# Raw rows normalised inside the experts, biases added by TensorE, routing moved closer to the softmax, and v evicted by two engines in the second layer

## The edit

- `stream` rows grow from 128 to 134 values, and take over the routing fields of `norm_x`, which is gone: token number, first expert, two weights, and, new, the reciprocal root and minus mean times that root. The raw rows are scattered.
- The experts' ScalarE normalises each 128x128 block of rows after its load (scale and bias from the row's last two values), three steps ahead; TensorE's transpose waits for it.
- The router's logits are taken from raw rows. Its weights have their column means taken off in setup, and `take` multiplies the logits by the reciprocal root.
- The bias rows go in as one more bfloat16 matmul of the v projection (first layer) and of the output map (second layer), from three-part splits made in setup. GpSimd's bias additions are gone.
- In the first layer, logits and ranks use the bank of the transposes instead of the projections' bank, the weights are split in steps 0 to 7 (two a step) instead of 2 to 17, and a quad's scatter starts one step earlier. In the second layer, it starts two iterations earlier, for its first half, and one for its second.
- In the second layer, ScalarE evicts two of the four 32-partition parts of v, VectorE the other two.
- The second layer reads `kept` into a buffer of its own, and combine writes its sums into one of its own.

```diff
-ROW = D + 4
+ROW = D + 6
...
-    k.stream = sb("stream", [P, TILES, D])
+    k.stream = sb("stream", [P, TILES, ROW])
...
-    k.rows = sb("rows", [P, 2, D])
+    k.offset = [sb("offset_a", [P, D], BF16), sb("offset_b", [P, D], BF16)]
...
+            dve.wait_ge(summed, 1)
+            nc.vector.tensor_tensor(k.wr[:, :], wr[:, :], psE[:, 0:EXPERTS], ALU.subtract)
             dve.wait_ge(bias_folded, 1)
-            nc.vector.tensor_tensor(k.rows[:, 1, :], k.rows[:, 1, :], psB[:, P:2 * P], ALU.add)
+            nc.vector.tensor_tensor(rows[:, 1, :], rows[:, 1, :], psB[:, P:2 * P], ALU.add).then_inc(parted, 1)
+
+            dve.wait_ge(parted, 1)
...
+            for layer, offset in enumerate(k.offset):
+                for j in range(3):
+                    nc.vector.tensor_copy(offset[32 * j:32 * j + 1, :], part[32 * j:32 * j + 1, j, layer, :])
...
             def root2(c):
                 u = c % 2
                 pool.wait_ge(moments2, c + 1)
-                nc.gpsimd.tensor_scalar(rstd2[u][:, :], mom2[u][:, :, 1], EPS, None, ALU.add).then_inc(part_rooted2, 1)
-                pool.wait_ge(part_rooted2, c + 1)
-                nc.gpsimd.tensor_tensor(rstd2[u][:, :], rstd2[u][:, :], k.const[:, C_ROOT:C_TOKEN].to_broadcast([P, BATCH]),
-                                        ALU.pow).then_inc(rooted2, 1)
-
-            def bias_values(c):
-                pool.wait_ge(normed, c + 1)
-                tile = k.stream[:, c * BATCH:(c + 1) * BATCH, :]
-                nc.gpsimd.tensor_tensor(tile, tile, k.rows[:, 0, :].unsqueeze(1).to_broadcast([P, BATCH, D]), ALU.add)\
-                    .then_inc(based, 1)
+                rows = k.stream[:, c * BATCH:(c + 1) * BATCH, :]
+                nc.gpsimd.tensor_scalar(root_in2[u][:, 0, :], mom2[u][:, :, 1], EPS, None, ALU.add)
+                nc.gpsimd.tensor_scalar(root_in2[u][:, 1, :], mom2[u][:, :, 0], -1.0, None, ALU.mult).then_inc(part_rooted2, 1)
+                pool.wait_ge(part_rooted2, 2 * c + 1)
+                nc.gpsimd.tensor_tensor(rows[:, :, D + 4], root_in2[u][:, 0, :], k.const[:, C_ROOT:C_TOKEN].to_broadcast([P, BATCH]),
+                                        ALU.pow).then_inc(part_rooted2, 1)
+                pool.wait_ge(part_rooted2, 2 * c + 2)
+                nc.gpsimd.tensor_tensor(rows[:, :, D + 5], root_in2[u][:, 1, :], rows[:, :, D + 4], ALU.mult).then_inc(rooted2, 1)
             def residual(p):
...
-                                            norm_x[:, t, :], None).then_inc(sent, 16)
+                                            k.stream[:, t, :], None).then_inc(sent, 16)
             for p in range(-4, 2 * QUADS + 6):
                 c = p // 2
+                if p % 2 == 0 and 0 <= c - 2 < QUADS:
+                    root2(c - 2)
                 if 0 <= p - 2 < PAIRS:
                     residual(p - 2)
-                if p % 2 == 0:
-                    for t in range((c - 3) * BATCH, (c - 3) * BATCH + 2):
+                if p % 2:
+                    for t in range((c - 2) * BATCH, (c - 2) * BATCH + 2):
+                        if 0 <= t < TILES:
+                            dispatch(t)
+                else:
+                    for t in range((c - 3) * BATCH + 2, (c - 3) * BATCH + 4):
                         if 0 <= t < TILES:
                             dispatch(t)
                     if 0 <= c + 2 < QUADS:
                         root1(c + 2)
-                else:
-                    if 0 <= c + 2 < QUADS:
-                        bias_values(c + 2)
-                    for t in range((c - 3) * BATCH + 2, (c - 3) * BATCH + 4):
-                        if 0 <= t < TILES:
-                            dispatch(t)
-                    if 0 <= c - 1 < QUADS:
-                        root2(c - 1)
-                if 0 <= p - 2 < 2 * EXPERTS:
-                    weight_low(p - 2)
+                if 0 <= p < EXPERTS:
+                    weight_low(2 * p)
+                    weight_low(2 * p + 1)
...
             def project_v(c):
-                if c >= 3:
-                    pe.wait_ge(taken, c - 2)
-                else:
-                    pe.wait_ge(q_out, c + 1)
+                pe.wait_ge(q_out, c + 1)
+                for cls in range(2):
+                    nc.tensor.matmul(psX[BLK * cls:BLK * (cls + 1), :], k.ones[:, 0:BLK],
+                                     k.offset[0][:, cls * 64:(cls + 1) * 64].unsqueeze(1).to_broadcast([P, 2 * BATCH, 64]),
+                                     start=True, stop=False, tile_position=(0, BLK * cls))
                 for tb in range(2 * BATCH):
                     for cls in range(2):
                         last = nc.tensor.matmul(
                             psX[BLK * cls:BLK * (cls + 1), tb * 64:(tb + 1) * 64], xT[c % 2][:, tb * BLK:(tb + 1) * BLK],
-                            k.wv[0][:, cls * 64:(cls + 1) * 64], start=True, stop=True, tile_position=(0, BLK * cls))
+                            k.wv[0][:, cls * 64:(cls + 1) * 64], start=False, stop=tb == 2 * BATCH - 1, tile_position=(0, BLK * cls))
                 last.then_inc(v_ready, 1)
...
             def turn_x2(c):
-                pe.wait_ge(normed2, c + 1)
-                pe.wait_ge(flat_copied, min(8 * (c + 2) + 3, 4 * PAIRS))
-                for t in range(BATCH):
-                    last = nc.tensor.transpose(psP[0][:, t * P:(t + 1) * P], norm_x[:, c * BATCH + t, 0:D], k.ident)
+                pe.wait_ge(summed, 2 * c + 2)
+                pe.wait_ge(flat_copied, min(8 * (c + 2), 4 * PAIRS))
+                if c == QUADS - 1:
+                    pe.wait_ge(spotted, c)
+                for t in range(BATCH):
+                    last = nc.tensor.transpose(psP[1][:, t * P:(t + 1) * P], k.stream[:, c * BATCH + t, 0:D], k.ident)
                 last.then_inc(turned2, 1)
             def route_logits(c):
                 pe.wait_ge(copied2, c + 1)
-                if c + 3 < QUADS:
-                    pe.wait_ge(q_out, c + 4)
-                elif c >= 1:
-                    pe.wait_ge(spotted, c)
-                for t in range(BATCH):
-                    last = nc.tensor.matmul(psX[:, t * EXPERTS:(t + 1) * EXPERTS], x2T[:, t * P:(t + 1) * P], k.wr[:, :],
+                for t in range(BATCH):
+                    last = nc.tensor.matmul(psP[1][:, t * EXPERTS:(t + 1) * EXPERTS], x2T[:, t * P:(t + 1) * P], k.wr[:, :],
                                             start=True, stop=True)
                 last.then_inc(logits, 1)
@@ -522,9 +545,8 @@
                 u = c % 2
                 pe.wait_ge(picked, c + 1)
-                if c + 3 < QUADS:
-                    pe.wait_ge(v_out, c + 4)
-                out = psX[:, 0:BATCH * EXPERTS].rearrange("p (t e) -> p t e", e=EXPERTS)
+                pe.wait_ge(flat_copied, min(8 * (c + 2) + 4, 4 * PAIRS))
+                out = psP[1][:, 0:BATCH * EXPERTS].rearrange("p (t e) -> p t e", e=EXPERTS)
...
+                if gp == 0 and w == 1 and c >= 2:
                     if p % 2 == 0:
-                        pe.wait_ge(copied, min(c + 2, QUADS))
-                    elif c >= 2:
-                        pe.wait_ge(copied2, c - 1)
+                        pe.wait_ge(taken, c - 1)
+                    else:
+                        pe.wait_ge(spotted, c - 1)
...
-                if even and 0 <= c - 3 < QUADS:
-                    route_ranks(c - 3)
                 if behind:
                     mixing(p - 1)
+                if even and 0 <= c - 2 < QUADS:
+                    route_logits(c - 2)
                 if even and 0 <= c + 1 < QUADS:
                     project_k(c + 1)
-                if not even and 0 <= c - 2 < QUADS:
-                    route_logits(c - 2)
                 if here:
                     turn(p, 0, 0)
                     turn(p, 0, 1)
@@ -623,9 +644,11 @@
                     turn(p, 1, 0)
                     turn(p, 1, 1)
                 if even and 0 <= c - 2 < QUADS:
-                    turn_x2(c - 2)
+                    route_ranks(c - 2)
                 if not even and 0 <= c + 2 < QUADS:
                     turn_x(c + 2)
+                if not even and 0 <= c - 1 < QUADS:
+                    turn_x2(c - 1)
...
-            def normalise2(c):
-                dve.wait_ge(rooted2, c + 1)
-                for t in range(BATCH):
-                    last = nc.vector.tensor_scalar(norm_x[:, c * BATCH + t, 0:D], k.stream[:, c * BATCH + t, :],
-                                                   mom2[c % 2][:, t, 0:1], rstd2[c % 2][:, t:t + 1], ALU.subtract, ALU.mult)
-                last.then_inc(normed2, 1)
...
+            def take(c):
+
+                dve.wait_ge(logits, c + 1)
+                dve.wait_ge(rooted2, c + 1)
+                scale = k.stream[:, c * BATCH:(c + 1) * BATCH, D + 4:D + 5]
+                nc.vector.tensor_tensor(logit[:, :, :], psP[1][:, 0:BATCH * EXPERTS].rearrange("p (t e) -> p t e", e=EXPERTS),
```

(173 more changed lines are left out.)

215 lines of the change are left out of this document (110 added, 105 removed).

## The computation

```python
def _layernorm(x, axis=-1, eps=1e-05):
    m = jnp.mean(x, axis=axis, keepdims=True)
    v = jnp.var(x, axis=axis, keepdims=True)
    return (x - m) / jnp.sqrt(v + eps)

def _L0_attn_a_ref(x, Wq, bq, Wk, bk, Wv, bv):      # 16 heads, blocks of 64
    v = (x @ Wv + bv).reshape(B, nb, bs, H, d)      # q and k alike
    scores = jnp.einsum('bnihd,bnjhd->bnhij', q, k) * scale
    attn = jax.nn.softmax(scores, axis=-1)
    return jnp.einsum('bnhij,bnjhd->bnihd', attn, v).reshape(B, S, D)

def _L0_attn_b_ref(x, w_tor, b_tor, in_proj_w, in_proj_b, out_w, out_b):
    xt = x @ w_tor.T + b_tor
    q, k, v = jnp.split(xt @ in_proj_w.T + in_proj_b, 3, axis=-1)
    scores = jnp.einsum('bhqd,bhkd->bhqk', q * scale, k) + bias
    o = jnp.einsum('bhqk,bhkd->bhqd', jax.nn.softmax(scores, axis=-1), v)
    return o.transpose(2, 0, 1, 3).reshape(S, B, E) @ out_w.T + out_b

def _L0_ffn_ref(x, Wr, Wg, Wu, Wd):                 # 8 experts, 2 for each token
    top_vals, top_idx = jax.lax.top_k(flat_x @ Wr, TOP_K)
    rw = jax.nn.softmax(top_vals, axis=-1)
    h = jax.nn.silu(flat_x @ Wg[e]) * (flat_x @ Wu[e])
    eo = (h @ Wd[e]) * DEPTH_SCALE                  # weighted by rw and added up

x = x + _L0_attn_a_ref(_layernorm(x), ...)
x = x + _L0_ffn_ref(_layernorm(x), ...)
x = x + _L0_attn_b_ref(_layernorm(x), ...)
x = x + _L0_ffn_ref(_layernorm(x), ...)
```

## Baseline

| | us |
|---|---|
| median of 3 runs | 1034.59 |
| lowest, highest | 1024.11, 1037.85 |
| profiled execution, its own time | 1031.89 |
| its span in the trace | 1030.1 |
| busy in the span: TensorE / VectorE / ScalarE / GpSimd | 747.7 / 516.8 / 474.4 / 396.1 |
| scatter of the first layer, GpSimd, 64 instructions | 63.6 |
| scatter of the second layer, GpSimd, 64 instructions | 62.3 |

### Its profile

How to read it: one execution, slowest core, us unless ns; L and a number is a source line. 1 busy time by engine, 2 the same in 40 slices (tenths; PEclk the granted TensorE clock), 3 DMA queues, 4 the chain that set the end, 5 groups by cost and what they waited for, 6 DMA issues and landing times. The chain is left out here.

```text
span 1030.1 us, 26881 instructions
## 1 busy us (share of the span) xinstructions
PE 747.7 (73%) x8764; PEld 609.3 (59%) x8765; DVE 516.8 (50%) x1810; ACT 474.4 (46%) x876; POOL 396.1 (38%) x458
## 2 busy tenths in 40 slices
PE   1698778774079999999247888764204999999950
PEld 0365545553068888888224676653203888888840
DVE  3467655565236555555144465434312555555524
ACT  0688655542045555555037987521002555555520
POOL 1233654556513333333322144356871333333320
PEclk9999886865579999999757999866556999999985
DMA  6002211221111111111151000000121111111107
GB/s 198 1 12 70 67 33 58 68 63 35 61 36 47 47 48 47 47 49 41 43 158 39 24 4 4 19 28 32 34 69 34 49 48 47 47 47 47 47 24 245
DMA packets 54046, 54.51 MB, mean 53 GB/s; under 512 B 8273, under 2 KB 43473, under 8 KB 53969
## 3 DMA queue, kind: packets, MB, share of 16 engines
q1 hardware_dynamic: 42608, 32.19, 11.2%
q0 software_dynamic: 8704, 18.11, 5.5%
q10 hardware_dynamic: 2656, 3.15, 0.9%
HBM read 29.51 MB, written 23.90 MB: 52 GB/s over the span
## 5 line engine op out<-in xcount | busy, mean ns | idle before, releaser
L1581 POOL DMA_INDIRECT expert_out<-moe_a_out,moe_a_place x72 | 69.2, 961 | 154.8 <-DVE moe_a_out L1716 154.8
L1581 POOL DMA_INDIRECT expert_out<-moe_b_out,moe_b_place x72 | 69.1, 960 | 152.8 <-DVE moe_b_out L1716 152.8
L1613 PE MATMUL wide<-wgu,moe_a_hi 128*128 x288 | 97.6, 420 | 0.6 <-DVE moe_a_lo L1688 0.6
L1613 PE MATMUL wide<-wgu,moe_b_hi 128*128 x288 | 96.7, 417 | 0.4 <-issue 0.4
L441 POOL DMA_INDIRECT routed<-la_norm_x,la_place x64 | 63.6, 994 | 37.4 <-issue 19.3
L1629 PE MATMUL wide<-wd,moe_b_hidT 128*128 x576 | 76.4, 276 | 1.0 <-DVE moe_b_out L1716 0.7
L1629 PE MATMUL wide<-wd,moe_a_hidT 128*128 x576 | 76.3, 275 | 1.0 <-DVE moe_a_out L1716 0.7
L1669 ACT ACTIVATE moe_a_glow<-wide 128x512 f32<-128x512 f32 x72 | 43.1, 598 | 70.4 <-PE wide L1613 70.3
L1669 ACT ACTIVATE moe_b_glow<-wide 128x512 f32<-128x512 f32 x72 | 43.1, 598 | 69.6 <-PE wide L1613 69.5
L1629 PEld LDWEIGHTS wide<-wd,moe_b_hidT 128*128 128x128 f32 x576 | 70.0, 192 | 1.6 <-issue 1.6
L1629 PEld LDWEIGHTS wide<-wd,moe_a_hidT 128*128 128x128 f32 x576 | 70.0, 192 | 1.4 <-issue 1.4
(11 more groups left out here) (257 smaller groups left out, 1726.3 us busy)
## 6 DMA issues: line engine op xcount, KB each, us to landing
moe_a_rows<-routed SPq DMA_DIRECT2D x72, 66.0 KB
moe_b_rows<-routed SPq DMA_DIRECT2D x72, 66.0 KB
lb_outs<-expert_out SPq DMA_DIRECT2D x8, 512.0 KB
la_stage<-in_wg SPq DMA_DIRECT2D x8, 256.0 KB, 2.6
la_stage<-in_wu SPq DMA_DIRECT2D x8, 256.0 KB, 2.7
wd<-in_wd SPq DMA_DIRECT2D x8, 256.0 KB, 3.3
kept<-stream SPq DMA_DIRECT2D x8, 256.0 KB
stream<-kept SPq DMA_DIRECT2D x8, 256.0 KB
```

What stands on the lines that cost most here:

```text
L1581: pool.indirect_dma_start(d.expert[:, :], bass.IndirectOffsetOnAxis(ap=place[s % 4][:, 0:1], axis=0), out[u][:, :], None).then_inc(stored[ ...
L1613: last = nc.tensor.matmul(ps[u][:, :], x[u][:, :], w(j, part), start=i == 0, stop=i == 2)
```

## On the chip

Slower: a run takes 10.1% more time than it did.

The changed kernel takes 1130.08 us (median of 10 runs, 1128.37 to 1131.34); the kernel before takes 1028.31 us in the same comparison. The ratio is 1.1012, with a 95% interval of 1.0982 to 1.1042: slower by 10%. Ratios and their intervals leave out executions that ran over 1.5% above the fastest of the same kernel, so they differ a little from the ratio of the medians. The profiled execution spans 1128.5 us.

A forecast was written before the change was run, and what follows sets the result against it. GpSimd was taken to pace the second layer's second half, with ScalarE nearly full earlier. Terms of -30, -7, -8 and some -10 us, less small costs, summed to about -50 us: 984 us, range 962 to 1008.

The forecast's parts named there:

- The first layer's loop gains some 10 us, though new waits may eat that: First layer's loop, no full engine: fewer waits on the projections' bank give some -10 us; transposes' routing waits can eat that.
- GpSimd sets the pace of the second layer's later half, and ScalarE is nearly full before that, so relief of either is gain: Second layer: GpSimd takes 14.82 us a quad in the second half, 3.18 removable; ScalarE is nearly full early.
- The split of v takes some 7 us away: Second layer: two 0.63 us evictions leave ScalarE for each of 8 quads, up to -10 us, counted as -7.
- The second layer's end gets about 30 us shorter, since GpSimd no longer writes normalised rows and starts its scatters earlier: Second layer's end: some 16 scatters (about 20 us) move under the softmax, three normalisations (9.5 us) leave: about -30 us.
- The first layer's end gets about 8 us shorter: First layer's end: four scatters (5 us) and two weight splits of about 1.27 us leave the tail: -8 us.
- The experts lose about 1 us each, and the bias matmuls and setup 3 us: Experts: normalisation of about 0.5 us a step fits on ScalarE, +1 us a stage; setup and bias matmuls add some 3.
- The strongest way to a slower kernel is ScalarE waiting for row loads in the experts: Experts: 0.5 us on each of 144 steps, +72 us, ending at 1057 us; slower by over 2% had chance 0.03.

## Afterwards

### Why the prediction was wrong

The prediction was 984 us, faster by 4%; measured were 1130.08 us against 1028.31, slower by 10% (ratio 1.1012, interval 1.0982 to 1.1042).

**The main cause.** The change also moved small steps of VectorE ahead of the softmax reductions in its queue, and those steps wait for TensorE. Most of all the divide, which reads the attention's output after mixing, ScalarE's copy and TensorE's transposes: it now belongs to the pair (first layer) or half quad (second layer) whose output TensorE is only about to make, where before it mostly came up when that output was there. VectorE works in order, so it stands still while the next scores lie ready; it then shifts them (subtracts the maximum) late, and TensorE waits for that shift before it can overwrite the scores' banks. In the second layer's loop, from its first to its last softmax reduction, VectorE's wait at the divide rose from 21.0 to 59.1 us, and TensorE's wait for the shift ahead of the next scores from 1.3 to 49.4 us. In the first layer's loop the wait at the divide rose from 7.7 to 70.6 us, TensorE's wait for the shift only from 5.2 to 15.6; TensorE's busy time rose there from 150.75 to 183.51 us at a lower granted clock (0.75 instead of 0.82). With the divides alone put back the changed kernel took 1063.19 us, 67 of the 102 us lost; with the early divides alone the kernel before went from 1033.57 to 1097.82 us (single executions all three).

The queue's order is plain in the trace: a reduction whose scores were begun at 166.99 us, and done some 2 us later, began at 181.20, behind a divide that had waited 8.98 us. The Trainium skill states that VectorE's queue is strictly first in, first out (PSUM — Partial Sum Buffer, Engine vs sequencer instructions); the trace agrees.

The steps of the prediction, one by one:

- *The first layer's loop gains some 10 us, though new waits may eat that.* This is the step that failed, with the next one. The loop went from 185.0 to 237.3 us. The prediction looked for new waits on TensorE, at the bank shared with the routing, and not on VectorE. With the divides put back the loop took 195.6 us; with VectorE's read of the router's logits alone moved back behind the second reduction it took 234.0. The new bank and the rest of the change seem to account for some 7.5 us of it: with divides, logits and v's eviction all undone and the bank kept as changed, the loop took 192.5.
- *GpSimd sets the pace of the second layer's later half, and ScalarE is nearly full before that, so relief of either is gain.* Wrong for the loop; the sum has no term for the new order of VectorE there, which is to say it put it at nothing. The loop went from 141.4 to 210.6 us. GpSimd had not held it before: it was busy for 46.38 of 141 us and waited 47.7 and 31.9 us for VectorE's moments. Of ScalarE it is true from 570 to 620 us (busy for 44.80 of 50 us), but over the loop it was busy for 99.79 us of 141 before and 85.93 us of 210 after. No engine fills the loop, so that hand-overs between them must decide; which of them do was shown only by the placements tried. Only behind the last reduction, from 704.80 to 774 us, does GpSimd run without a gap as predicted.
- *The split of v takes some 7 us away.* Wrong in sign. With v on ScalarE alone the changed kernel took 1115.45 us (one execution), 14.6 us less. 12.2 of them lie ahead of the loop: VectorE stood for 17.83 us at its part of the first quad's v, which TensorE projects only after both halves of that quad's scores and the next quad's k and q, and the first softmax reduction waited behind it.
- *The second layer's end gets about 30 us shorter, since GpSimd no longer writes normalised rows and starts its scatters earlier.* Near in size, but in part by luck. From the last softmax reduction to the experts' first load it took 77.0 us instead of 103.7, with 16 scatters fewer, as predicted, and 12.10 us a quad for GpSimd instead of 14.82. But with divides, logits and v's eviction undone, in a loop of 153.1 us instead of 210.6, only 8 scatters had moved ahead and the end was only 8.0 us shorter; with the divides alone put back, in a loop of 165.9 us, it was 10 scatters and 10.3 us. It seems that the slow loop gave GpSimd the time to get ahead.
- *The first layer's end gets about 8 us shorter.* Right: 50.8 us instead of 60.0, with four scatters fewer, and 46.2 with the three placements undone.
- *The experts lose about 1 us each, and the bias matmuls and setup 3 us.* Right within some 2 us where it can be seen: the experts took 223.6 us instead of 224.6 and 228.9 instead of 228.2, with the normalisation at 485 ns a step, and the first reduction came 0.8 us later. What the bias matmuls cost in the loops was not separated.
- *The strongest way to a slower kernel is ScalarE waiting for row loads in the experts.* It did not happen: after a stage's first load ScalarE waited for loads 0.8 us in all in the first experts stage and 0.55 in the second. The 0.5 us a step was an estimate that no row of the trace gave. The way that did happen was not named.

The result lies 146 us above the prediction. Most of it, 102 us, is what three placements cost: with the divides, VectorE's read of the logits (in the second layer with the ranks and places behind it) and v's eviction undone, and everything else of the change kept, the kernel took 1028.07 us against 1025.54 (ratio 1.0011, interval 0.9978 to 1.0044). The three placements are the whole net loss. The order of a queue had no term in the sum. The other 44 us are forecast gains that did not come even so.

**What the kernel with the three placements undone also says.** It is level with the kernel before and not 50 us faster, so the prediction would have missed without the three placements too. Its ends are 13.8 and 8.0 us shorter, but its loops are 7.5 and 11.7 us longer (192.5 and 153.1 us) than before. The 30 us at the second layer's end were mis-sized for a loop of normal length, and the 10 us in the first loop did not come. Which steps still cost time in the loops was not tried. VectorE now waits there 38.3 us for the logits and 11.1 us for the ranks in the first loop (29.0 and nothing over 0.5 us before) and 38.4 us at the divide in the second (21.0 before); and the second loop's granted clock was 0.80 in this trace against 0.88.

**Waits in one queue do not add.** From 120 to 278 us of the first layer the changed kernel's VectorE waited 41.6 us at its read of the logits. With that step moved behind the second reduction, the loop was 3.3 us shorter, hardly more than executions of that kernel differ: the wait there fell by 12.3 us and that at the divide rose by 8.8. In the kernel before, early divides waited 43.1 us in the first layer's loop from 107 us on and cost it 11.6, since they took the place of waits for the logits and for ScalarE that had stood there. A wait shows where an engine stands; what it costs shows only when it is taken away.

### What to carry to other kernels

When a change moves steps nearer to their producers in an in-order queue, list for each engine what stands behind the moved step and is ready before it; a step of 0.4 us that waited 9 us in front of 2.4 us of reduction and shift that were ready lengthened the loop, though the busiest engine, TensorE, was busy for only 77% of the one loop and 69% of the other. Price the work that goes away, and then walk one period of the trace in the new order, for every engine and not only for the one whose queue looks critical. Give a second engine its share of an eviction only where its operand is there when its queue reaches it, the first iteration included. And where work is to move from a stage's end into the loop ahead of it, ask whether the loop has the time for it: 16 scatters moved in the slow loop, 8 in the one of normal length.

### What the runs showed of the hardware

The granted clock of TensorE fell where VectorE's waits lengthened the loops: in the second layer's loop it was 0.88 before and 0.70 after, between the levels of 1.2 GHz (0.50) and 2.4 GHz (1.00), and TensorE was busy 112.60 us in the one and 144.85 us in the other with about the same matmuls (3277 and 3105 recorded). The same mixing matmul took 205 ns before and 246 ns after, and the score matmul 291 and 386 ns. In the first layer's loop the clock was 0.82 and 0.75, and TensorE's busy time 150.75 and 183.51 us (2062 and 2180 matmuls recorded). So TensorE's busy time grew by some 32 us in each loop, beside its waits; how much of the loss that makes was not separated. The clock did not go with these waits alone: with all three placements undone it was 0.88 in the first loop and 0.80 in the second, where TensorE waited for the shift only 4.2 us.
